# Perceiver block with a routed feed-forward stage: other part bounds, and the routing work moved inside the piece loop

## The chip, the cores and the metric

The kernel runs on one core of a Trainium2 chip. The metric is the device time of one execution in microseconds (us), lower is better. A measurement of this kernel tells differences of about half a per cent from no change.

## The reference, cut to what matters

The input `x` has 32 x 64 = 2048 rows (tokens) of 128 numbers. Three blocks follow each other; each normalises its input and adds its output to `x`. The first is attention over a context, the second a scan along the sequence. The third is the one that the change touches:

```python
def layer(xt, router, W1, W2):            # W1 (16,128,512), W2 (16,512,128)
    probs = softmax(xt @ router)          # 16 experts
    w, idx = max(probs), argmax(probs)
    out = 0
    for i in range(16):
        h = silu(xt @ W1[i]) @ W2[i]
        out += where(idx == i, w, 0)[:, None] * h
    return out
xt = layernorm(x)
for router in routers:                    # 4 layers, one router each
    xt = layer(xt, router, W1, W2)        # no residual between them
x = x + xt
```

Only the chosen expert of a row counts, so a layer is a sort of the rows by expert, a product with each expert's weights, and a decision for the next layer that needs the finished rows of this one.

## The kernel before, in words

Every engine has its own program, written out by hand in one order, and semaphores tie the programs together. Nothing is scheduled at run time; an instruction that waits holds up all that stands behind it on its engine.

Attention and scan take the first 185 us. Then come four layers. A layer has 16 tiles of 128 sorted rows and works through PIECES = 31 pieces; a piece is one tile with one expert (a tile that holds the border between two experts is visited twice). `piece_steps` runs step(i) for i = 0 to 32 on each of TensorE (PE), ScalarE (ACT) and VectorE (DVE), and the three are pipelined:

- PE in step i: for i < 16 it transposes input tile i (L904); it multiplies piece i - 1 by W1 (L915, 8 matmul records); in the layers that route (the first three of the four) it transposes the finished tile i - 18 (L883); it multiplies piece i - 2 by W2 (L930, 8 records); and it computes the finished tile's router logits (L851). Two operands are chosen at run time: a register is loaded from `piece_tile` or `piece_expert` (`entry`, L223) for each.
- ACT in step i: copies the W1 of piece i (L587), copies transposed inputs (L590), takes tanh for piece i - 1 (L596), copies the transposed finished tile (`evac_yT`, L575).
- DVE in step i: makes h of piece i - 1 from the tanh (L1300), then adds piece i - 2 with its weight into the finished rows `yrows` (L1310, which counts up `y_ready`).

The transpose of finished tile t (`transpose_y`) waits until pieces 0 to t + 15 are in `yrows`. So the transpose of step i + 1 needs the L1310 of step i.

The next layer's routing is done in five parts of the 16 tiles (PARTS). For a part whose last tile is z - 1, `ending(i - k)` picks the step: `largest` (maximum logit, L1155 and L1159, DVE) at i = z - 1 + 18; `exponentials` (ACT, L557, one instruction a tile) and `choose` and `weigh` (DVE, L1167 to L1179, seven small instructions, most waiting for the one before) at 19; `ranks` (PE, L834 and L847) at 20; `put` (DVE, L1194 to L1197), which gives the rows their places and counts up `place_ready`, at 21. What falls behind step 32 is written out after the loop. On GpSimd (POOL), `scatter_rows` issues one indirect DMA a tile (L389) as soon as its part has places, and `gather_rows` of the next layer (L406) starts when all scatters have landed and the first sources are known. In layer 0, gather t waits for the transpose of tile t - 4.

After the loop DVE computes the next layer's tables (`begin_layer`), while PE runs matmuls that nothing reads (`stay_warm`, L764).

The DRAM buffer `expert_rows` is filled with zeros once, by 16 DMAs of 1056 KB from SP's queue (L251, `clear_region`). Twelve go out during the scan; the last four wait in layer 0 for the 14th input transpose (`xT_mm`). The first scatter needs all 16.

Of the kernel before, what the change touches and what calls it, by code (L numbers as in the profile page):

```python
# [22 lines left out]
def perceiver_block(nc, x, ctx, mask, Wq, bq, Wk, bk, Wv, bv, Wo, bo, A, Wb, bb, Wc, bc, Wd, bd,  # L23
# [8 lines left out]
    NT = N // P  # L32
# [7 lines left out]
    PC = 32  # L40
    FC = FF // P
    FIRST = 4
    PARTS = [(0, 4), (4, 8), (8, 11), (11, 14), (14, 16)]
    QUARTERS = [(4 * q, 4 * q + 4) for q in range(4)]
    assert D == P and T == P and S * 2 == P and NG == 4 and E == 16 and L % 2 == 0

# [12 lines left out]
    with ExitStack() as stack:  # L59
# [180 lines left out]
        @block.sync  # L240
        def _(sp):
            sp.dma_start(xs[:, 0:FIRST, :], x_t[:, 0:FIRST, :]).then_inc(s["x_first_loaded"], 16)
            def load_ctx(t, u, first, last):
                if t >= 2:

                    wait_alone(sp, s["tr_done"], t - 1)
                sp.dma_start(cx[:, u, :, :], ctx_t[:, ds(t * BT, BT), :]).then_inc(ctx_loaded[u], 16)

            def clear_region(e):

                sp.dma_start(region[e * N:(e + 1) * N, :].rearrange("(p k n) d -> p k (n d)", p=P, k=4),  # L251
                             zero_rows[:].unsqueeze(1).broadcast_to([P, 4, 4 * ROW])) \
                    .then_inc(s["region_cleared"], 16)

            load_ctx(0, 0, True, False)
            for dst, src in attention_weights:
                sp.dma_start(dst, src).then_inc(s["w_loaded"], 16)
            load_ctx(1, 1, True, False)
            sp.dma_start(xs[:, FIRST:NT, :], x_t[:, FIRST:NT, :]).then_inc(s["x_loaded"], 16)
            sp.wait_ge(s["consts_pool"], 1)  # L260
            for dst, src in later_weights:
                sp.dma_start(dst, src).then_inc(s["later_loaded"], 16)
            for t in range(2, NT):
                load_ctx(t, t % 2, False, False)
                for e in ([2 * t - 4, 2 * t - 3] if t < 4 else [t]):
                    sp.dma_start(w1[:, e * FF:(e + 1) * FF], W1[e]).then_inc(s["w1_loaded"], 16)
                    sp.dma_start(w2[:, e * FF:(e + 1) * FF].rearrange("p (c d) -> p c d", c=FC),
                                 W2[e].rearrange("(c p) d -> p c d", p=P)).then_inc(s["w2_loaded"], 16)
            sp.wait_ge(s["zeros_ready"], 1)
            sp.wait_ge(s["x_updated"], NT)  # L270
            for e in range(E - 4):
                clear_region(e)
            sp.wait_ge(s["x2_ready"], 4)
            sp.dma_start(out_t, xs[:]).then_inc(s["x2_stored"], 16)
            sp.wait_ge(s["xT_mm"], NT - 2)
            for e in range(E - 4, E):
                clear_region(e)
            sp.wait_ge(s["x2_stored"], 16)
# [168 lines left out]
        def _(act):  # L447
# [129 lines left out]
            def one_layer(layer):  # L577
                routes = layer + 1 < L
                act.wait_ge(s["pieces_ready"], layer + 1)

                def step(i):
                    if i < PIECES:

                        e = entry(piece_expert, i, mybir.EngineType.Activation, E - 1)
                        if i >= 2:
                            act.wait_ge(s["h_mm"], layer * PIECES + (i - 1))
                        a.copy(w1_piece[:, i % 2, :], w1[:, ds(e * FF, FF)]).then_inc(s["w1_staged"], 1)  # L587
                    if i < NT:
                        act.wait_ge(s["xT_mm"], layer * NT + (i + 1))
                        a.copy(xT[:, i * P:(i + 1) * P], banks[i % 2][:, 0:P]).then_inc(s["xT_evac"], 1)  # L590
                    if 0 <= i - 1 < PIECES:
                        j = i - 1
                        act.wait_ge(s["h_mm"], layer * PIECES + (j + 1))
                        if j >= 2:
                            act.wait_ge(s["h_ready"], layer * PIECES + (j - 1))
                        a.activation(th[:, j % 2, :], banks[2 + j % 2][:, :], ACT.Tanh, scale=0.5) \  # L596
                            .then_inc(s["tanh_done"], 1)
                    if routes and 0 <= i - 18 < NT - 1:
                        evac_yT(layer, i - 18)
                    if routes:  # L600
                        for b in ending(i - 19):
                            exponentials(layer + 1, b)

                piece_steps(step)
                if routes:
                    evac_yT(layer, NT - 1)
                    exponentials(layer + 1, 4)
# [7 lines left out]
        def _(pe):  # L615
# [252 lines left out]
            def one_layer(layer):  # L868
# [26 lines left out]
                def step(i):  # L895
# [24 lines left out]
                        last.then_inc(s["h_mm"], 1)  # L920
                    if routes and 0 <= i - 18 < NT - 1:
                        transpose_y(i - 18)
                    if 0 <= i - 2 < PIECES:
                        j = i - 2
                        e = entry(piece_expert, j, mybir.EngineType.PE, E - 1)
                        pe.wait_ge(s["h_ready"], count(j + 1))
                        if j >= 2:
                            pe.wait_ge(s["y_ready"], count(j - 1))
                        for c in range(FC):
                            last = mm(banks[6 + j % 2][:, 0:D], hh[:, j % 2, c * P:(c + 1) * P],  # L930
                                      w2[:, ds(e * FF + c * P, P)], start=(c == 0), stop=(c == FC - 1))
                        last.then_inc(s["y_mm"], 1)
                    if routes and 0 <= i - 18 < NT - 1:
                        logits_y(i - 18)
                    if routes:
                        for b in ending(i - 20):
                            ranks(r, b)

                piece_steps(step)
                if routes:  # L940
                    transpose_y(NT - 1)
                    ranks(r, 3)
                    logits_y(NT - 1)
                    ranks(r, 4)
                    stay_warm(banks[7], 34)
# [6 lines left out]
        def _(dve):  # L952
# [324 lines left out]
            def one_layer(layer):  # L1277
# [13 lines left out]
                def step(i):  # L1291
                    if layer > 0 and i + 2 < NT:
                        scale(layer, i + 2)
                    if 0 <= i - 1 < PIECES:
                        j = i - 1
                        dve.wait_ge(s["tanh_done"], count(j + 1))
                        if j >= 2:
                            dve.wait_ge(s["y_mm"], count(j - 1))

                        v.scalar_tensor_tensor(hh[:, j % 2, :], th[:, j % 2, :], 1.0, banks[2 + j % 2][:, :],  # L1300
                                               ALU.add, ALU.mult).then_inc(s["h_ready"], 1)
                    if 0 <= i - 2 < PIECES:

                        j = i - 2
# [7 lines left out]
                    if routes:  # L1312
                        for b in ending(i - 18):
                            largest(r, b)
                        for b in ending(i - 19):
                            choose(r, b)
                            weigh(r, b)
                        for b in ending(i - 21):
                            put(r, b)
                    elif 0 <= i - 17 < NT:  # L1320
                        finish(i - 17)

                piece_steps(step)
                if routes:
                    put(r, 3)
                    largest(r, 4)
                    choose(r, 4)
                    weigh(r, 4)
# [43 lines left out]
```

## Time and profile before

| | before |
|---|---|
| three runs, us | 561.51, 562.86, 564.89 |
| median, us | 562.86 |
| the profiled execution, us | 561.51 |
| its span, first to last instruction, us | 559.8 |
| busy share of the span: PE, DVE, ACT, POOL | 85%, 60%, 52%, 35% |
| mean granted TensorE clock | 0.952 of full |
| layers 0 to 3 begin their first pieces at about, us | 213, 305, 395, 487 |
| the output scatter ends the span, us | 525 to 555 |

A row of a timeline gives start, duration, engine, source line, operation, what it writes and reads; in square brackets stands how long the engine was idle before it and who released it. The ends of PE's matmuls are modelled.
### The profile page before, as it was taken

The numbers are of one execution on the slowest core, as the hardware profiler recorded it, in microseconds if no ns is written. First come the engines' busy times: TensorE is split into PE (matmuls) and PEld (weight loads), VectorE is DVE, ScalarE is ACT, GpSimd is POOL, SyncE is SP. The second block draws the span as 40 slices with busy tenths as digits, with TensorE's granted clock in tenths as the row PEclk, the third lists the DMA queues.
The fourth block names the chain that finished last, engine by engine and source line by source line (L and its number), as shares of the span: only waits on it lengthen the run. The fifth ranks groups of instructions, "written<-read, shape, count | busy, mean of one in ns | idle before, by whom it ended". The sixth has DMA issues, their size and how long they took to land.

```text
span 559.8 us, 16456 instructions
## 1 busy us (share of the span) xinstructions
PE 477.6 (85%) x5868; PEld 402.2 (72%) x5868; DVE 337.2 (60%) x912; ACT 292.5 (52%) x785; POOL 193.4 (35%) x238
## 2 busy tenths in 40 slices
PE   1689999999877887989878899987799997889991
PEld 1367777777646647979864899873599986389991
DVE  3468777777756784445556564566465554655671
ACT  1277767767755505646531565641465652156650
POOL 8233322331011006400246440235641034642485
PEclk9999999999998978999987999997999997799996
DMA  5552333110059941180011100001110001110133
GB/s 147 167 150 60 88 97 96 51 51 4 3 194 390 377 124 47 33 310 2 21 36 44 36 26 2 17 26 39 40 40 1 4 21 35 44 40 21 16 35 28
DMA packets 39052, 41.43 MB, mean 74 GB/s; under 512 B 5056, under 2 KB 26944, under 8 KB 38976
## 3 DMA queue, kind: packets, MB, share of 16 engines
q1 hardware_dynamic: 31024, 30.68, 16.7%
q0 software_dynamic: 5888, 8.63, 6.8%
q10 hardware_dynamic: 2064, 1.08, 0.7%
q8 instruction: 51, 0.84, 0.6%
q14 instruction: 25, 0.20, 0.1%
HBM read 16.65 MB, written 23.72 MB: 72 GB/s over the span
## 4 chain that ended last, share of the span: by engine, by line
PE 62%; DVE 13%; POOL 7%; ACT 6%; issue 6%; another core or an unknown queue 2%; DMA 2%; ACTq 0%; DVEq 0%; POOLq 0%
PE bank L915 17%; PE bank L930 17%; PE bank L710 6%; PE bank L691 5%; POOL out_dram L430 4%; PE bank L669 3%; DVE ppT L1045 2%; PE bank L851 1%; PE bank L663 1%; PE bank L904 1%; PE bank L650 1%; PE bank L639 1%; DMA xin<-expert_rows,source_i 1%; ACT ex L557 1%
## 5 line engine op out<-in xcount | busy, mean ns | idle before, releaser
L1300 DVE SCALAR_TENSOR_TENSOR pp<-pp,bank 128x512 f32<-128x512 f32 x124 | 85.3, 688 | 103.0 <-ACT pp L596 95.1
L930 PE MATMUL bank<-w,pp 128*128 x992 | 137.2, 282 | 11.6 <-DVE pp L1300 6.2
L915 PE MATMUL bank<-vm,ppT 128*128 x992 | 137.0, 281 | 0.3
L930 PEld LDWEIGHTS bank<-w,pp 128*128 128x128 f32 x992 | 121.3, 193 | 20.2 <-issue 17.0
L596 ACT ACTIVATE pp<-bank 128x512 f32<-128x512 f32 x124 | 74.1, 598 | 110.4 <-PE bank L915 97.2
L915 PEld LDWEIGHTS bank<-vm,ppT 128*128 128x128 f32 x992 | 122.2, 194 | 1.3 <-issue 0.8
L587 ACT COPY ppT<-w 128x512 f32 x124 | 76.7, 619 | 33.2 <-DVE piece_tile L1264 18.9
L389 POOL DMA_INDIRECT expert_rows<-yrows,place_i x48 | 46.7, 972 | 129.5 <-DVE place_i L1197 117.7
L492 ACT ACTIVATE pp<-bank,nmax 128x128 f32<-128x128 f32 x256 | 67.8, 424 | 0.0
L406 POOL DMA_INDIRECT xin<-expert_rows,source_i x48 | 46.0, 959 | 41.8 <-PE bank L904 30.2
L1310 DVE SCALAR_TENSOR_TENSOR yrows<-bank,wpiece,yrows 128x128 f32 x124 | 43.1, 347 | 21.0 <-PE bank L930 12.8
L764 PE MATMUL bank<-trib,onesb 128*128 128x512 bf16 x186 | 50.8, 438 | 0.0
L1030 DVE TENSOR_REDUCE nmax<-bank 128x4 f32<-128x512 f32 x64 | 41.0, 684 | 11.4 <-PE bank L669 11.4
L331 POOL TENSOR_TENSOR qm<-qT,own_head 128x256 f32<-128x256 f32 x32 | 18.9, 613 | 83.3 <-ACT kT L482 83.3
L691 PE MATMUL bank<-ident,pp 128*128 128x128 f32 x256 | 40.8, 282 | 7.3 <-DVE ppT L1045 5.8
L764 PEld LDWEIGHTS bank<-trib,onesb 128*128 128x128 bf16 x186 | 20.1, 111 | 26.5 <-issue 11.7
L691 PEld LDWEIGHTS bank<-ident,pp 128*128 128x128 f32 x256 | 27.4, 141 | 14.7 <-ACT pp L492 9.1
L500 ACT COPY ppT<-bank 128x512 f32<-128x512 f32 x32 | 18.9, 589 | 33.6 <-PE bank L691 33.6
L406 POOL DMA_INDIRECT xin<-token_rows,source_i x16 | 15.5, 969 | 49.6 <-DVE source_i L1244 38.4
L430 POOL DMA_INDIRECT out_dram<-yrows,token_i x16 | 25.0, 1560 | 16.2 <-DVE yrows L1288 11.6
L1045 DVE COPY ppT<-bank 128x512 f32<-128x512 f32 x32 | 20.7, 686 | 9.7 <-PE bank L710 9.4
L590 ACT COPY vm<-bank 128x128 f32<-128x128 f32 x64 | 17.1, 267 | 17.3 <-issue 9.4
(205 smaller groups left out, 633.5 us busy)
## 6 DMA issues: line engine op xcount, KB each, us to landing
expert_rows<-zero_rows SPq DMA_DIRECT2D x16, 1056.0 KB, 11.3
w<-in_L_ffn_W_dram SPq DMA_DIRECT2D x32, 256.0 KB, 3.5
cx<-in_ctx_dram SPq DMA_DIRECT2D x16, 128.0 KB, 2.6
token_rows<-yrows ACTq DMA_DIRECT2D x1, 1056.0 KB, 6.9
out_dram<-xs SPq DMA_DIRECT2D x1, 1024.0 KB, 14.1
xs<-in_x_dram SPq DMA_DIRECT2D x1, 768.0 KB, 5.7
expert_rows<-yrows,place_i POOLq DMA_INDIRECT x48
xin<-expert_rows,source_i POOLq DMA_INDIRECT x48, 2.5
```

The source lines that it names most:

```text
L389: g.indirect_dma_start(out=region, out_offset=bass.IndirectOffsetOnAxis(ap=place_i[:, t:t + 1], axis=0), in_=yrows[(r + 1) % 2][:, t, :], ...
L406: g.indirect_dma_start(out=xin[:, t, :], out_offset=None, in_=token_rows if layer == 0 else region, in_offset=bass.IndirectOffsetOnAxis(ap ...
L430: g.indirect_dma_start(out=out_rows, out_offset=bass.IndirectOffsetOnAxis(ap=token_i[:, t:t + 1], axis=0), in_=yrows[0][:, t, 0:D], in_off ...
L492: last = a.activation(pp[:, r, k * T:(k + 1) * T], banks[r][:, k * T:(k + 1) * T], ACT.Exp, bias=nmax[:, r, k:k + 1], scale=1.0)
L587: a.copy(w1_piece[:, i % 2, :], w1[:, ds(e * FF, FF)]).then_inc(s["w1_staged"], 1)
L596: a.activation(th[:, j % 2, :], banks[2 + j % 2][:, :], ACT.Tanh, scale=0.5) \
L691: last = nc.tensor.transpose(bank[:, k * P:(k + 1) * P], pp[:, r, k * P:(k + 1) * P], ident[:])
L764: mm(bank[:, :].rearrange("p (k t) -> p k t", k=4), onesb[:], trib[:].unsqueeze(1).broadcast_to([P, 4, P]), start=True, stop=True)
L915: last = mm(banks[2 + j % 2][:, c * P:(c + 1) * P], w1_piece[:, j % 2, c * P:(c + 1) * P], xT[:, ds(tile_of[j] * P, P)], start=True, stop= ...
L930: last = mm(banks[6 + j % 2][:, 0:D], hh[:, j % 2, c * P:(c + 1) * P], w2[:, ds(e * FF + c * P, P)], start=(c == 0), stop=(c == FC - 1))
L1300: v.scalar_tensor_tensor(hh[:, j % 2, :], th[:, j % 2, :], 1.0, banks[2 + j % 2][:, :], ALU.add, ALU.mult).then_inc(s["h_ready"], 1)
L1310: v.scalar_tensor_tensor(sorted_tile, banks[6 + j % 2][:, 0:D], wpiece[:, j:j + 1], sorted_tile, ALU.mult, ALU.add).then_inc(s["y_ready"], 1)
```

## The change

The part bounds become 4, 3, 3, 3, 3 tiles. The loop steps of `exponentials`, `choose`, `weigh` and `ranks` keep their distance to a part's last tile, but their position within a step changes, and `put` comes one step earlier. `ranks(r, 3)` and `put(r, 3)` now fall into the loop; in place of the first stand two matmuls that nothing reads. The last four clears wait for the 8th instead of the 14th input transpose.

```diff
-    PARTS = [(0, 4), (4, 8), (8, 11), (11, 14), (14, 16)]
+    PARTS = [(0, 4), (4, 7), (7, 10), (10, 13), (13, 16)]
...
-            sp.wait_ge(s["xT_mm"], NT - 2)
+            sp.wait_ge(s["xT_mm"], NT // 2)
             for e in range(E - 4, E):
                 clear_region(e)
...  ScalarE, step(i): behind the input copy, ahead of the tanh
+                    if routes:
+                        for b in ending(i - 19):
+                            exponentials(layer + 1, b)
                     if 0 <= i - 1 < PIECES:
...
                     if routes and 0 <= i - 18 < NT - 1:
                         evac_yT(layer, i - 18)
-                    if routes:
-                        for b in ending(i - 19):
-                            exponentials(layer + 1, b)
...  TensorE, step(i): between the transpose of y and W2's products
                     if routes and 0 <= i - 18 < NT - 1:
                         transpose_y(i - 18)
+                    if routes:
+                        for b in ending(i - 20):
+                            ranks(r, b)
                     if 0 <= i - 2 < PIECES:
...
                     if routes and 0 <= i - 18 < NT - 1:
                         logits_y(i - 18)
-                    if routes:
-                        for b in ending(i - 20):
-                            ranks(r, b)

                 piece_steps(step)
                 if routes:
                     transpose_y(NT - 1)
-                    ranks(r, 3)
+                    stay_warm(banks[7], 2)
                     logits_y(NT - 1)
                     ranks(r, 4)
...  VectorE, step(i): behind h (L1300), ahead of the sum into yrows (L1310)
+                    if routes:
+                        for b in ending(i - 19):
+                            choose(r, b)
+                            weigh(r, b)
+                        for b in ending(i - 20):
+                            put(r, b)
                     if 0 <= i - 2 < PIECES:
...
                     if routes:
                         for b in ending(i - 18):
                             largest(r, b)
-                        for b in ending(i - 19):
-                            choose(r, b)
-                            weigh(r, b)
-                        for b in ending(i - 21):
-                            put(r, b)
...
                 piece_steps(step)
                 if routes:
-                    put(r, 3)
                     largest(r, 4)
                     choose(r, 4)
                     weigh(r, 4)
```

## Rows read from the trace of the kernel before

**Rows 1.** The page: busy time and share, and the chain that ended last, by engine.
```profile
PE 477.6 (85%) x5868; PEld 402.2 (72%) x5868; DVE 337.2 (60%) x912; ACT 292.5 (52%) x785; POOL 193.4 (35%) x238
...
PE 62%; DVE 13%; POOL 7%; ACT 6%; issue 6%; another core or an unknown queue 2%; DMA 2%; ACTq 0%; DVEq 0%; POOLq 0%
```

**Rows 2.** Windows: stretch, length, busy by engine, then granted clock, DMA share, GB/s.
```profile
344.00:362.00 18.00, 17.94 (x157) 16.80 (x157) 9.94 (x29) 10.99 (x29) 2.00 (x2) 1.00 0.02 5
...
237.50:250.20 12.70, 10.13 (x78) 8.87 (x75) 5.00 (x10) 6.17 (x13) 1.47 (x1) 1.00 0.90 339
...
465.00:470.00 5.00, 2.68 (x15) 2.11 (x16) 2.16 (x8) 1.53 (x5) 0.21 (x2) 0.84 0.04 14
```

**Rows 3.** Timeline of PE in layer 1, steps 22 and 23.
```profile
350.26 1.14 PE L915 MATMUL bank<-vm,ppT 128*128 x8
...
353.52 0.27 PE L883 MATMUL bank<-ident,yrows 128*128 128x128 f32 x1
353.69 1.15 PE L930 MATMUL bank<-w,pp 128*128 x8
```

**Rows 4.** Timeline of ACT in the same stretch, step 22 and the next copy.
```profile
351.44 0.60 ACT L596 ACTIVATE pp<-bank 128x512 f32<-128x512 f32 x1 [1.04 <-PE bank L915]
...
352.08 1.15 ACT L557 ACTIVATE ex<-bank,nmx,xin 128x16 f32<-128x16 f32 x4
353.08 0.65 ACT L587 COPY ppT<-w 128x512 f32 x1
```

**Rows 5.** Timeline of DVE in the same stretch, then a part of three tiles.
```profile
350.96 0.17 DVE L1159 TENSOR_TENSOR nmx<-nmx,xin 128x4 f32<-128x4 f32 x1
352.07 0.69 DVE L1300 SCALAR_TENSOR_TENSOR pp<-pp,bank 128x512 f32<-128x512 f32 x1 [0.94 <-ACT pp L596]
...
353.26 0.22 DVE L1167 TENSOR_REDUCE mx<-ex 128x4 f32<-128x64 f32 x1 [0.18 <-ACT ex L557]
...
354.69 0.17 DVE L1179 SCALAR_TENSOR_TENSOR yrows<-mx,sm 128x4 f32<-128x4 f32 x1
354.77 0.69 DVE L1300 SCALAR_TENSOR_TENSOR pp<-pp,bank 128x512 f32<-128x512 f32 x1
355.38 0.34 DVE L1310 SCALAR_TENSOR_TENSOR yrows<-bank,wpiece,yrows 128x128 f32 x1
...
371.49 0.20 DVE L1167 TENSOR_REDUCE mx<-ex 128x3 f32<-128x48 f32 x1
...
372.87 0.16 DVE L1179 SCALAR_TENSOR_TENSOR yrows<-mx,sm 128x3 f32<-128x3 f32 x1
```

**Rows 6.** Timeline of layer 1 where PE waits for a sum into yrows.
```profile
363.75 0.35 DVE L1310 SCALAR_TENSOR_TENSOR yrows<-bank,wpiece,yrows 128x128 f32 x1 [1.52 <-remote]
...
364.16 0.33 PE L883 MATMUL bank<-ident,yrows 128*128 128x128 f32 x1 [1.00 <-DVE yrows L1310]
364.72 1.15 PE L930 MATMUL bank<-w,pp 128*128 x8 [0.23 <-issue]
...
365.15 0.60 ACT L596 ACTIVATE pp<-bank 128x512 f32<-128x512 f32 x1 [1.95 <-remote]
```

**Rows 7.** Timeline of DVE and POOL behind layer 1's last piece.
```profile
379.88 0.35 DVE L1310 SCALAR_TENSOR_TENSOR yrows<-bank,wpiece,yrows 128x128 f32 x1 [1.05 <-PE bank L930]
...
382.60 0.21 DVE L1194 TENSOR_TENSOR rk<-bank,ohb 128x48 f32<-128x48 f32 x1 [0.92 <-PE bank L847]
...
385.97 0.17 DVE L1197 CAST place_i<-place 128x2 int32<-128x2 f32 x1
...
388.61 0.96 POOL L389 DMA_INDIRECT expert_rows<-yrows,place_i  x1 [0.30 <-issue]
391.68 0.99 POOL L406 DMA_INDIRECT xin<-expert_rows,source_i  x1 [2.10 <-DVE source_i L1206]
```

**Rows 8.** PE's register loads (ns min/median/max), and the 8th input transpose of layer 0.
```profile
L223 PEldq TENSOR_LOAD <-piece_tile x124: 296/302/1034, 210.1 to 543.1; - x124
...
226.08 0.27 PE L904 MATMUL bank<-ident,xin 128*128 128x128 f32 x1
```

## The prediction

> **What bounds the kernel now.** I read the page first, then the windows, then PE, ACT and DVE side by side over one routing part. The page [rows 1] shows PE busy 85% of the span and 62% of the chain that ended last; DVE has 13% of the chain. An average doesn't tell whether a stage has slack, so I took the windows [rows 2]: from 344 to 362, inside layer 1's steps with routing, PE is busy 17.94 of 18.00 us at clock 1.00. There a microsecond that PE waits is a microsecond of the kernel, in each of the three layers that route. DVE and ACT are busy 10 to 11 of these 18 us; they have time, but what counts is when one result comes. PE's transpose of the finished tile (L883) in step i + 1 needs the sum into yrows (L1310) of step i. That is the thread that the change pulls at.
>
> **The moved decision.** A part's exponentials now go ahead of the tanh, and choose and weigh go between h (L1300) and that sum. All of it lands in front of the L1310 on which PE's next transpose waits. Layer 1, part 0, step 22, four tiles, by today's rows:
>
> - The maxima are ready at 350.96 + 0.17 = 351.13 [rows 5], so the exponentials start at 351.15. They hold ACT from 352.08 to 353.08, 1.00 us [rows 4]. The tanh goes at 352.15, not 351.44: 0.71 late.
> - h (L1300) goes at 352.07 + 0.71 = 352.78 [rows 5].
> - choose starts one L1300 later. Two DVE starts of which the first is an L1300 are 0.61 apart (354.77 and 355.38), so 353.39.
> - From choose's first start to weigh's last start is 354.69 - 353.26 = 1.43 us [rows 5]: 354.82.
> - The L1310 follows. Its register load begins when the instruction ahead of it starts; the same 0.61 us is the shortest pitch to an L1310 that a row shows, so it starts at 355.43.
> - A transpose that waits for it starts 0.41 later (363.75 and 364.16) [rows 6]: 355.84. Today it starts at 353.52 [rows 3]. PE loses 2.32 us.
> - When that transpose has waited, PE's W2 products start 0.56 behind it (364.16, 364.72), and 0.17 when it hasn't (353.52, 353.69) [rows 3, 6]: their register load begins only once the transpose is off. Another 0.39 us.
>
> With three tiles the exponentials hold ACT for three quarters of it, 0.75 (tanh 0.46 late), and choose to weigh takes 372.87 - 371.49 = 1.38 [rows 5]. That gives 352.53, 353.14, 354.52, 355.13, 355.54: 2.02 us, and 0.39. The decisions fall in steps 22, 25, 28 and 31. Before step 32 the 0.39 is paid today already. A layer therefore costs 2.71 + 2 x 2.41 + 2.02 = 9.55 us, and three layers 28.7.
>
> Bounds for the 12 stalls: below, the stall is what outlasts the slack of today if the seven small instructions overlap better, and the 0.61 falls to 0.1; 1.4 us each, 17. Above, 2.7 each, 32. I take 28.7, since every piece of it is a row of the same instructions.
>
> **What goes away in the loop.** Today the decision stands behind the sum and holds up only the next h (354.77, right behind weigh's 354.69) [rows 5]. That h is needed a step and a half later. It costs between 0 and 0.6 us a layer; I take 0.3, in all -1.
>
> **The tail.** From the start of the last sum (379.88) to the last place (385.97) is 6.09 us [rows 7]. Part 3's choose, weigh and put stand in it, with a wait of 0.92 for its ranks. They leave: largest(4) then waits only for the last tile's transpose, copy and logits, about 1.5 us behind the sum instead of 3.3. Three tiles instead of two give 0.25 back in the exponentials and about 0.15 in choose and put. The last place, done 6.26 behind the sum's start today (385.97 + 0.17), comes 1.4 us sooner, at 4.86. POOL, though, then has three scatters behind it, not two. By its pitch of 1.27 (0.96 and 0.30 idle) the last starts at 379.88 + 4.86 + 0.27 + 2.54, 7.67 behind the sum, where it is 8.73 today (388.61). The gather follows the last scatter by 3.07 (391.68) [rows 7]: -1.06 a layer, -3.2. Bounds: 0, if the 0.92 of waiting falls on the last logits instead, and -4.2. PE's two unread matmuls lie beside the copy by ACT. ranks(3), some 17 small matmuls, now stands ahead of the last W2 products: +0.3 a layer, +0.9. The other ranks cost PE the same on either side of L930, and put lies beside L930's 1.15 us.
>
> **The scatters.** A few microseconds into a run of scatters, PE's results come late. The sum at 363.75 and the tanh at 365.15 waited 1.52 and 1.95 us for nothing the profile names, and PE's last ranks are late by 0.92 [rows 6, 7]. A layer has two runs of four and one of five today, afterwards one of four and four of three. Runs of three should delay less, and partly while PE already waits for the sum. I take 1.1 us off a layer, -3.3; bounds 0 and -5.
>
> **The clears.** The eighth transpose is at 226.08 [rows 8] and today's trigger is about 11.4 us later, so four clears run from 226.4 to about 238.4, no longer from 238 to 250. Under them PE is busy 10.13 of 12.70 us [rows 2], because its register loads, of which a step has two, take up to 1034 ns instead of 302 [rows 8]. The new place has the same loads a step and as full a PE, so the cost moves along: 0. Bounds -0.5 and +3, the latter if gathers 11 to 15, issued in this stretch, come late. They are issued four transposes ahead of their use. By the Trainium skill, "DMA: Bandwidth & Descriptors", Queues, rings and completion order, an engine takes turns between its queues, packet by packet; by this rule the gathers share with the clears and stay inside that lead, and the term is 0. No row of before has gathers beside clears.
>
> **The sum.** 28.7 - 1 - 3.2 + 0.9 - 3.3 + 0 = +22.1 us. The profiled execution took 561.51 us (span 559.8 and 1.7 around it), which gives 583.6; the median of the runs shown is 1.35 higher, 585.0. I forecast 584.
>
> **Rivals.**
>
> 1. *Faster: the sum isn't late.* If DVE had room between h and L1310, only the tail would count: -3.2 and perhaps the -3.3 of the scatters, about 558. For it: DVE is busy only 9.94 of 18 us [rows 2]. It decides from the point where the added time is below the slack: today's sum starts about 0.65 behind the L1300 of 352.07 and ends near 353.07, and the transpose starts at 353.52; about 0.4 us. The insertion is five times that. Chance 7%.
> 2. *The clock falls.* With stalls of 2 us PE is busy about 6.8 of 9.2 us in three steps, 74%. At 80% (237.5 to 250.2) [rows 2] the clock stays 1.00; at 2.68 of 5.00 busy (465 to 470) it is granted 0.84. Where a scatter's delay and a stall meet, at the end of the loop, that is near. Products at half clock take twice as long; two to five us a layer more: 584 + 6 to 15, about 593. By the Trainium skill, "TensorE: Matmul & The Clock Gate", HAM oscillation, PE that waits between bursts is throttled again and again; by this rule, too, the time would be about 593. The 80% stretch speaks against it. Chance 12%.
> 3. *Half is absorbed.* PE's late results beside scatters and the new waits coincide, since places come earlier, or the L1310 starts closer behind weigh: 17 instead of 28.7, about 572. Chance 15%.
> 4. *The clears delay the gathers.* If a gather must wait for all that SP has queued, up to 12 us, less the lead of four steps: +3 to +5 once, about 588. Chance 3%.
> 5. *Nothing in sum.* The stall is real, but one part in three only: 12 x 0.7 - 7, about 564. Chance 3%.
>
> The forecast itself has 60%. All but the first and the fifth are slower by over 0.5% (2.8 us, about what a measurement of this kernel can tell from no change): 90%; within 0.5% 3%; faster 7%. The forecast's own range is 578 to 591. Down to rival 3 and up to rival 2, it becomes 569 to 596.
>
> **What would show it.** In the trace after: an L883 in steps 23, 26, 29 and 32 of each routing layer that waits 1 to 2 us, released by DVE yrows L1310; L1167 directly behind L1300, and L1310 behind L1179; L557 ahead of L596; a shorter way from the last L1310 to the first L406 (11.8 us today, about 10.7 after); clears from 226 with PE's idle time beside them; clock 1.00 in the loop. It is wrong if these L883 hardly wait (rival 1), or if a step without a decision is longer than today's 2.3 us (rival 2).

## The result, and the profile after

| | before | after |
|---|---|---|
| median, us | 562.18 | 587.88 |
| runs, us | 560.49 to 564.89 (4) | 586.32 to 591.73 (4) |
| ratio, 95% interval | | 1.0462 [1.0393, 1.0533] |
| the profiled execution, its span, us | 561.51, 559.8 | 582.74, 581.0 |
| mean granted clock | 0.952 | 0.930 |

The kernel is 4.6% slower. The forecast was 584, with 578 to 591 as its own range. The profiled execution, for which the sum was made (583.6), took 582.74; it is the quickest seen of this kernel, 0.6% below the lowest of the four runs. In the experiments below a median is over all executions and a ratio over those of the faster state alone; one of weigh_back's four (582.19 us) was in the slower one.

The page of the kernel after: busy time, granted clock in 40 slices, the chain that ended last, and the group of the waiting transpose.

```profile
PE 492.7 (85%) x5865; PEld 417.4 (72%) x5865; DVE 337.3 (58%) x912; ACT 294.8 (51%) x785; POOL 193.6 (33%) x238
...
PEclk9999999999898789998877999896899989799996
...
PE 57%; DVE 16%; POOL 8%; issue 7%; ACT 7%; DMA 3%; DVEq 1%; ACTq 0%; POOLq 0%
...
L883 PE MATMUL bank<-ident,yrows 128*128 128x128 f32 x48 | 15.4, 320 | 20.6 <-DVE yrows L1316 20.6
```

Two shares hide what happened: PE is busy 85% of the span, as before [rows 1]. But its busy time grew by 15 us although the work is the same: some of it ran at the lower clock. And the chain moved from PE (62 to 57%) to DVE (13 to 16%) and ACT. The waits of PE, total us, times, longest, before and then after (L1310 has become L1316):

```profile
PE bank L883 <- DVE yrows L1310: 5.1, 8, 1.6
```
```profile
PE bank L883 <- DVE yrows L1316: 20.6, 15, 2.3
```

Fifteen waits: the twelve decisions, 1.33 to 2.33 us each, and one of 0.32 behind the last piece of each layer. The first decision of layer 1 (step 22, answering to [rows 3, 4, 5]) in the timeline after:

```profile
359.57 1.14 PE L915 MATMUL bank<-vm,ppT 128*128 x8
...
360.26 0.17 DVE L1159 TENSOR_TENSOR nmx<-nmx,xin 128x4 f32<-128x4 f32 x1
...
360.46 1.13 ACT L557 ACTIVATE ex<-bank,nmx,xin 128x16 f32<-128x16 f32 x4 [0.72 <-DVE nmx L1159]
...
361.47 0.60 ACT L599 ACTIVATE pp<-bank 128x512 f32<-128x512 f32 x1
...
362.11 0.69 DVE L1300 SCALAR_TENSOR_TENSOR pp<-pp,bank 128x512 f32<-128x512 f32 x1 [1.68 <-ACT pp L599]
...
362.29 0.40 PE L851 MATMUL bank<-rt,yT 128*128 128x16 f32 x2 [0.41 <-ACT yT L575]
...
362.71 0.21 DVE L1167 TENSOR_REDUCE mx<-ex 128x4 f32<-128x64 f32 x1
...
364.14 0.17 DVE L1179 SCALAR_TENSOR_TENSOR yrows<-mx,sm 128x4 f32<-128x4 f32 x1
364.70 0.35 DVE L1316 SCALAR_TENSOR_TENSOR yrows<-bank,wpiece,yrows 128x128 f32 x1 [0.39 <-issue]
...
365.11 0.33 PE L883 MATMUL bank<-ident,yrows 128*128 128x128 f32 x1 [1.44 <-DVE yrows L1316]
...
365.72 1.15 PE L933 MATMUL bank<-w,pp 128*128 x8
366.85 2.04 PE L915 MATMUL bank<-vm,ppT 128*128 x8
```

From L915 to the transpose it is 5.54 us, where it was 3.26 (350.26 to 353.52) [rows 3]: 2.28 late; the working said 2.32. Each stage stands where it was put: the tanh behind the exponentials, the chain of 1.43 us (362.71 to 364.14), the sum 0.56 behind weigh, PE 0.41 behind the sum. The wait at L883 is shorter than the lateness (1.44 of 2.28) because PE also stands 0.41 ahead of the logits (L851), for a copy of yT that the exponentials and the tanh hold up, and because products that else overlap don't. The last row shows what the sum left out: the L915 after the stall takes 2.04 us instead of 1.14, at the lower clock.

### The profile page after: what moved, and what is told of

Same layout as the page of the kernel before. It is cut to its first block, busy times and chain, and to the rows that moved or that the text cites. A ratio compares the mean times of both kernels' runs of the same rounds, so it can differ in the third digit from the quotient of the medians.

```text
span 581.0 us, 16450 instructions
## 1 busy us (share of the span) xinstructions
PE 492.7 (85%) x5865; PEld 417.4 (72%) x5865; DVE 337.3 (58%) x912; ACT 294.8 (51%) x785; POOL 193.6 (33%) x238
## 4 chain that ended last, share of the span: by engine, by line
PE 57%; DVE 16%; POOL 8%; issue 7%; ACT 7%; DMA 3%; DVEq 1%; ACTq 0%; POOLq 0%
PE bank L933 17%; PE bank L915 14%; PE bank L710 6%; PE bank L691 4%; POOL out_dram L430 4%; PE bank L669 3%; DVE pp L1300 2%; ACT pp L599 2%; DVE ppT L1045 2%; DVE yrows L1316 2%; PE bank L663 1%; DMA xin<-expert_rows,source_i 1%; PE bank L650 1%; PE bank L639 1%; PE bank L883 1%
## 5 line engine op out<-in xcount | busy, mean ns | idle before, releaser
L933 PE MATMUL bank<-w,pp 128*128 x992 | 143.0, 290 | 4.4 <-issue 2.3
L915 PE MATMUL bank<-vm,ppT 128*128 x992 | 140.5, 286 | 0.1
L933 PEld LDWEIGHTS bank<-w,pp 128*128 128x128 f32 x992 | 127.7, 201 | 10.1 <-issue 7.4
L915 PEld LDWEIGHTS bank<-vm,ppT 128*128 128x128 f32 x992 | 125.5, 198 | 1.1 <-issue 0.6
L389 POOL DMA_INDIRECT expert_rows<-yrows,place_i x48 | 46.6, 972 | 150.4 <-DVE place_i L1197 140.3
L587 ACT COPY ppT<-w 128x512 f32 x124 | 76.6, 618 | 35.6 <-DVE piece_tile L1264 31.6
L1316 DVE SCALAR_TENSOR_TENSOR yrows<-bank,wpiece,yrows 128x128 f32 x124 | 43.1, 347 | 24.4 <-PE bank L933 18.9
L764 PE MATMUL bank<-trib,onesb 128*128 128x512 bf16 x192 | 53.0, 438 | 0.0
L1030 DVE TENSOR_REDUCE nmax<-bank 128x4 f32<-128x512 f32 x64 | 41.0, 684 | 11.4 <-PE bank L669 11.4
L883 PE MATMUL bank<-ident,yrows 128*128 128x128 f32 x48 | 15.4, 320 | 20.6 <-DVE yrows L1316 20.6
L575 ACT COPY yT<-bank 128x128 f32<-128x128 f32 x48 | 12.8, 267 | 29.7 <-PE bank L883 29.7
```

The costliest lines, as they stand in the source:

```text
L389: g.indirect_dma_start(out=region, out_offset=bass.IndirectOffsetOnAxis(ap=place_i[:, t:t + 1], axis=0), in_=yrows[(r + 1) % 2][:, t, :], ...
L764: mm(bank[:, :].rearrange("p (k t) -> p k t", k=4), onesb[:], trib[:].unsqueeze(1).broadcast_to([P, 4, P]), start=True, stop=True)
L915: last = mm(banks[2 + j % 2][:, c * P:(c + 1) * P], w1_piece[:, j % 2, c * P:(c + 1) * P], xT[:, ds(tile_of[j] * P, P)], start=True, stop= ...
L1316: v.scalar_tensor_tensor(sorted_tile, banks[6 + j % 2][:, 0:D], wpiece[:, j:j + 1], sorted_tile, ALU.mult, ALU.add).then_inc(s["y_ready"], 1)
```

## Where the time lies, step by step

The distance from one transpose of a finished tile to the next is a step's length. Worked out from the starts of L883 in layer 1, in us (columns: from step 18, 19, ... to the next; the last is the loop from first to last):

| kernel | 18 | 19 | 20 | 21 | 22 | 23 | 24 | 25 | 26 | 27 | 28 | 29 | 30 | 31 | 32 | all |
|---|---|---|---|---|---|---|---|---|---|---|---|---|---|---|---|---|
| before | 2.67 | 2.27 | 2.28 | 2.31 | 2.28 | 2.48 | 2.44 | 2.27 | 3.45 | 3.34 | 2.23 | 2.27 | 3.25 | 2.76 | 2.28 | 38.6 |
| after | 2.67 | 2.28 | 2.27 | 2.27 | 4.57 | 3.58 | 2.89 | 4.18 | 2.74 | 2.28 | 4.18 | 2.75 | 2.28 | 4.19 | 3.51 | 46.6 |
| decision_only | 2.68 | 2.27 | 2.27 | 2.31 | 4.58 | 4.13 | 2.41 | 2.27 | 4.58 | 4.12 | 2.54 | 4.19 | 4.55 | 1.84 | 3.52 | 48.3 |
| weigh_back | 2.67 | 2.28 | 2.27 | 2.27 | 3.97 | 4.34 | 2.23 | 4.61 | 4.05 | 2.22 | 4.00 | 2.74 | 2.34 | 4.02 | 2.88 | 46.9 |
| decision_back | 2.67 | 2.28 | 2.27 | 2.27 | 2.28 | 3.55 | 2.44 | 3.58 | 3.58 | 2.40 | 3.08 | 3.25 | 2.41 | 2.72 | 4.22 | 43.0 |
| before_spread | 2.67 | 2.28 | 2.27 | 2.27 | 2.28 | 2.48 | 2.45 | 2.27 | 2.28 | 2.76 | 2.31 | 2.27 | 2.88 | 1.83 | 2.28 | 35.6 |

Read it so: 2.27 is a full PE. A decision of four tiles makes 4.57 (2.30 more) and the next step 2.74 where the clock is full (0.47 more); one of three tiles 4.18 (1.91 more), then 2.74. Before, the long steps (26, 27, 30, 31) lie beside the runs of scatters, and the row of before_spread, below, is without them.

In the loops of the three layers the kernel after is 11.4, 8.1 and 7.0 us longer, 26.5 in all. From the last transpose to the next layer's first gather it is 1.4 shorter. The rest of the difference of 21.2 between the spans (2.5 ahead of the first gather, -4.5 from the first gathers to the first L883s, -1.8 in the last layer) doesn't repeat as a whole in the other kernels with this order; I lay it to the single executions, which is not shown.

## Experiments

There are twelve. A ratio is to the kernel before, timed side by side with it, with its 95% interval.

### Which part of the decision costs

**decision_only**, the kernel before with nothing but the decision moved:

```diff
+                    if routes:
+                        for b in ending(i - 19):
+                            exponentials(layer + 1, b)
                     if 0 <= i - 1 < PIECES:
...
                                                ALU.add, ALU.mult).then_inc(s["h_ready"], 1)
+                    if routes:
+                        for b in ending(i - 19):
+                            choose(r, b)
+                            weigh(r, b)
                     if 0 <= i - 2 < PIECES:
```

> The kernel before with only the decision moved: exponentials ahead of the tanh, choose and weigh ahead of the sum; old part bounds (4, 4, 3, 3, 2), old ranks, put and clears. Theory 'the late sum': three decisions a layer have a transpose behind them (steps 22, 26, 29), 2.32 + 2.32 + 2.02 + 3 x 0.39 = 7.8 us a layer, three layers 23.5, so 582 to 590 us, about 585; the fourth falls in step 32 where no L883 of the loop follows. Rival 'parts, ranks, put or clears': no more than 570.

Measured: 583.63, 1.0323 [1.0273, 1.0373]. 3.2% slower by this edit alone, with all scatters, parts and clears as before. The stall is there: 4.58 in steps 22 and 26, and 4.19 in 29.

**decision_back**, the kernel after with that part undone: the exponentials stand again behind the copy of yT, and

```diff
-                        for b in ending(i - 19):
-                            choose(r, b)
-                            weigh(r, b)
                         for b in ending(i - 20):
                             put(r, b)
...
                             largest(r, b)
+                        for b in ending(i - 19):
+                            choose(r, b)
+                            weigh(r, b)
```

> The changed kernel with exponentials back behind the tanh and yT copy, and choose and weigh back behind the sum into yrows (L1310 of before). New part bounds, early ranks, early put and the earlier clears stay. Theory 'the late sum' (PE's next transpose waits for the sum that the decision now precedes): the whole loss of the loop goes and the shorter tail stays, so 555 to 563 us, about 560; no L883 waits above 0.5 us in steps 23, 26, 29 outside a run of scatters; clock 1.00 in the loop. Rival 'parts, ranks, put or clears cost the time': it stays at 580 to 590. Rival 'the lower clock is a cost of its own, not a result of the waits': dips to half clock inside the loop remain and the time is above 565.

Measured: 571.75, 1.0141 [1.0083, 1.0199]. Most of the loss goes, but not all: my expectation of 560 missed by 12 us. The waits of PE in this kernel, and the moment in the timeline:

```profile
PE bank L834 <- DVE ohb L1171: 9.4, 12, 2.0
...
PE bank L883 <- DVE yrows L1313: 3.8, 9, 0.5
```
```profile
367.01 0.21 DVE L1171 SCALAR_TENSOR_TENSOR ohb<-nth,eq 128x48 bf16<-128x48 f32 x1
...
367.27 0.19 PE L834 MATMUL bank<-ohb,onesb 128*128 128x32 bf16 x1 [0.44 <-DVE ohb L1171]
...
367.85 1.15 PE L933 MATMUL bank<-w,pp 128*128 x8 [0.30 <-issue]
```

The transposes hardly wait now; instead the ranks, which the change has put ahead of the W2 products, wait for a choice made behind the sum. Of the 12 waits only nine lie in the loop, three a layer, of 0.36 to 0.56 us, 4.1 in all; part 2's ranks don't wait. The other three, 5.4 us, are those of the last part behind the loop, and the kernel after has them too (5.4, 3, 2.0). The waits are the smaller part of the price. parts_old_order, below, is this kernel with ranks and put back in their old places: its three loops are 12.5 us shorter (38.3, 38.4, 38.7 against 42.9, 43.0, 42.1) and its median is 558.12. So early ranks and an early put without an early choice cost some 12 us; how much each costs, and how much the scatters that they bring forward, was not separated.

**choose_back**, choose and weigh behind the sum, the exponentials still ahead of the tanh.

> The changed kernel with choose and weigh back behind the sum, but the exponentials still ahead of the tanh. Splits the delay of the sum: by my working the exponentials make the tanh 0.46 to 0.71 us late, which the slack of about 0.4 us between sum and transpose and the wait of the logits for the yT copy turn into 0.1 to 0.4 us a part, 1 to 5 us in all above the kernel with both moved back; so 561 to 566 us. If the exponentials alone carry the loss (rival), it stays above 575.

Measured: 569.46, 1.0086 [1.0055, 1.0118], no more than decision_back. The ranks wait in the same places (8.4 us, 12 times, of which 3.0 in nine waits of the loop). Step 22, with four tiles of exponentials ahead of the tanh, is 2.97 instead of 2.28, step 23 gives 0.28 of it back (3.27 for 3.55), and with three tiles step 25 is 3.66 for 3.58: the exponentials' place alone costs next to nothing.

**weigh_back**, weigh alone behind the sum:

```diff
                             choose(r, b)
-                            weigh(r, b)
...
                             largest(r, b)
+                        for b in ending(i - 19):
+                            weigh(r, b)
```

> The changed kernel with weigh alone (three of the seven DVE instructions: L1177 to L1179) back behind the sum; choose stays ahead of it. Theory 'the late sum': the insertion is shorter by 354.69 - 354.10 = 0.6 us (starts of weigh's and choose's last instruction in the trace of before), and with it each of twelve waits: -7 us against 587.9, about 581. If any work between h and sum costs the same (a fixed price of the wait), no change.

Measured: 577.82, 1.0214 [1.0164, 1.0265]. The first stall falls from 4.57 to 3.97: 0.60 for the three instructions of weigh. A stall of three tiles takes 3.62 at clock 1.00 (step 28 of layers 0 and 2), not 4.18. By the medians this is 10 us under the kernel after, not the 7 expected; its clock in the loop is also higher in two of the three layers (below). Ahead of the sum, each small dependent instruction is paid by PE.

### Single terms

**clears_only**, the kernel before with the clears' trigger at the 8th transpose:

```diff
-            sp.wait_ge(s["xT_mm"], NT - 2)
+            sp.wait_ge(s["xT_mm"], NT // 2)
```

> The kernel before with only the last four clears moved to the eighth input transpose. Theory: the register loads of PE are slowed in the new place as in the old one, 0 +- 1 us, about 562. Rival 'gathers come late beside the clears': +3 to +5 us. Rival 'the place before was the costly one': -2 us or more, as the changed kernel's first stage of layer 0, 41.5 us instead of 43.6, may hint.

Measured: 562.88, 0.9978 [0.9941, 1.0015]: the term is 0, and a delay of the gathers (rival 4) is out. Windows of this kernel (stretch, length, busy of PE, PEld, DVE, ACT, POOL, clock, DMA share, GB/s):

```profile
226.00:238.70 12.70, 10.49 (x79) 9.23 (x79) 5.19 (x10) 6.89 (x15) 3.75 (x4) 1.00 1.00 367
```

PE is busy 10.49 of 12.70 us under the clears at the new place, 10.13 at the old one [rows 2]. The loss has moved along with them.

**dve_load_early**, the kernel after, with DVE's register load for the sum taken at the top of the step:

```diff
+                    if 0 <= i - 2 < PIECES:
+                        tile_of = entry(piece_tile, i - 2, mybir.EngineType.DVE, NT - 1)
                     if 0 <= i - 1 < PIECES:
...
                         j = i - 2
-                        tile_of = entry(piece_tile, j, mybir.EngineType.DVE, NT - 1)
```

> The changed kernel, with one edit: DVE loads the register of L1310 (L1316 in the changed kernel) at the top of its step, ahead of h, instead of right ahead of the sum. Theory 'the late sum': the sum then follows weigh by 0.1 us instead of 0.56 (364.14 to 364.70 in the trace of the changed kernel), the waiting transposes come 0.45 us sooner, twelve times: -5.4 us against the changed kernel's 587.9, about 582.5 (580 to 585). If the length of PE's waits is set by something else (late results beside scatters, the lower clock), the time stays within 1.5 us.

Measured: 581.66, 1.0310 [1.0242, 1.0378]: 6 us less than the kernel after by the medians, and the intervals don't overlap; the two profiled executions differ by only 0.5 us (spans 580.5 and 581.0). Its timeline:

```profile
362.76 0.17 DVE L1179 SCALAR_TENSOR_TENSOR yrows<-mx,sm 128x4 f32<-128x4 f32 x1
362.96 0.35 DVE L1317 SCALAR_TENSOR_TENSOR yrows<-bank,wpiece,yrows 128x128 f32 x1
```

The sum starts 0.20 behind weigh, not 0.56. That gap was the register load, queued behind the chain on DVE. The waits at L883 fall from 20.6 to 16.4 us, but only step 22 is shorter in full (4.20 for 4.57 in all three layers). Step 25 is longer (4.43, 4.46 and 4.38 for 4.18), since its tanh comes late, as in the next kernel.

**pe_load_early**, the same for PE's `piece_expert`, ahead of the transpose.

> The changed kernel, with one edit: PE loads the register of the W2 products ahead of the transpose of y instead of behind it. My term of 0.39 us behind each waited transpose: if it is real in the changed kernel, -0.39 x 9 = -3.5 us, about 584.4. If the small rank matmuls between transpose and products hide the load already (the gap from L883 to L933 is 0.61 us with the ranks in it), -1 us or nothing.

Measured: 585.43, 1.0406 [1.0344, 1.0468], not to be told from the kernel after. The W2 products now start 0.37 behind the waiting transpose (365.37 to 365.74) instead of 0.61, and a plain step falls from 2.27 to 2.23, but the three-tile stalls rise: 5.16, 4.65 and 4.64 in layer 1 for 4.18. In the first of them the tanh comes late:

```profile
369.08 1.14 PE L915 MATMUL bank<-vm,ppT 128*128 x8
...
371.30 0.97 POOL L389 DMA_INDIRECT expert_rows<-yrows,place_i  x1 [0.30 <-issue]
...
371.69 0.60 ACT L599 ACTIVATE pp<-bank 128x512 f32<-128x512 f32 x1 [0.86 <-PE bank L915]
```

It starts 1.47 us behind the modelled end of the L915 ahead of it, and the whole decision is late with it. POOL is then in a run of four scatters (367.41 to 371.30), as beside the late results of the kernel before. So this fits the scatters, but no run took them away here, and what carries the delay is open.

### The runs of scatters

The sum credited shorter runs with 1.1 us a layer on the strength of delays that nothing in the profile names [rows 6, 7]. Five kernels bear on it.

**parts_old_order**, the kernel before with the new bounds, the early clears, and ranks(3) in the last step of the loop; every order within a step as before.

> The kernel before with the new part bounds and the earlier clears; exponentials, decision, ranks and put where they stood within a step (put at 21), ranks of part 3 in the loop's last step, and the two unread matmuls in the tail. In the kernel with only the decision moved back, PE waited 9.4 us for DVE's one-hot rows (ohb) in 12 places: early ranks need an early decision. With the ranks behind the logits again that wait should go: 564.6 - 1 (tail) - 1 (fewer, shorter scatter runs), 559 to 564 us, about 562. Rival 'three-tile parts are themselves slower' (one decision more inside the loop, step 31): 566 or above.

Measured: 558.12, 0.9895 [0.986, 0.993]. The change's own parts are worth 1% when the decision stays behind the sum.

**parts_loads**, that with both register loads early.

> The kernel of parts_old_order with both register loads early (DVE's for the sum ahead of h, PE's for the W2 products ahead of the transpose). In that kernel the sum rarely follows an instruction closely, and PE seldom waits at the transpose, so 0 to -2 us against it, about 561. If a load early in the step lengthens the path of h, up to +2 us.

Measured: 556.53, 0.9876 [0.9822, 0.9931].

**before_spread**, the kernel before, with the scatters of one part held apart, one a step:

```diff
 for t in range(a, z):
+    if t > a and z + 19 + (t - a) <= PIECES:
+        pool.wait_ge(s["y_ready"], (r - 1) * PIECES + z + 19 + (t - a))
     g.indirect_dma_start(...)
```

> The kernel before, with the scatters of a part spread: behind its first, each waits for one more sum into yrows, so one scatter goes out a step instead of one every 1.27 us. Theory of the scatter term: PE's late results come beside runs of scatters; spread, the waits 'remote' of ACT and DVE inside the loop go (16.5 us in all in the trace of before, partly beside each other), the way from the first to the last L883 falls from 38.6 to about 37 us, and the kernel gains 3 to 5 us, to 559 to 561. If the late results have another cause, the waits stay and the time is 562 to 566.

Measured: 554.42, 0.9841 [0.9798, 0.9884]: 8 us, where I had expected 3 to 5. In the step table 26, 27, 30 and 31 are shorter by 1.17, 0.58, 0.37 and 0.93. The three loops are 11.2 us shorter, but from a layer's last transpose to the next gather it is 13.25, 13.26 and 12.04 instead of 11.45, 11.39 and 11.15: scatters held back in the loop bunch behind it, and 4.6 us of the gain are lost. The waits that end on nothing the profile names, in the kernel before:

```profile
ACT pp L596 <- remote: 9.4, 4, 3.5
...
DVE yrows L1310 <- remote: 7.1, 4, 2.4
```

and, of before_spread, POOL's timeline in layer 1 (the spacing is 2.3 to 2.6 us, 1.27 in a run) and the same kind of wait, none of which now lies in the loop:

```profile
359.23 0.98 POOL L391 DMA_INDIRECT expert_rows<-yrows,place_i  x1 [0.30 <-issue]
361.49 0.97 POOL L391 DMA_INDIRECT expert_rows<-yrows,place_i  x1 [1.28 <-DVE yrows L1312]
364.12 0.97 POOL L391 DMA_INDIRECT expert_rows<-yrows,place_i  x1 [1.66 <-DVE yrows L1312]
```
```profile
DVE rk L1196 <- remote: 5.4, 3, 1.9
...
ACT pp L598 <- remote: 1.7, 1, 1.7
```

**after_spread**, the same edit in the kernel after.

> The changed kernel with its scatters spread in the same way. My prediction put the scatter runs of the changed kernel at 1.1 us a layer less than those of the kernel before, so that some 2.4 us a layer would be left to win; the trace of the changed kernel has no wait 'remote' of ACT or DVE in the loop at all. If the runs still cost there, -5 us or more against 587.9. If the new waits for the sum had already swallowed them, within 2 us of it, 586 to 590. The clock's dips in the loop should stay in either case.

Measured: 588.05, 1.0407 [1.0376, 1.0437]; no gain, and the profile of the kernel after has no wait of this kind on ACT or DVE to begin with. That the delays of [rows 6, 7] run out while PE stands at its stalls fits, but was not shown by itself.

**parts_loads_spread**, parts_loads with the scatters apart.

> The kernel of parts_loads with the same spreading. If the scatter term is real, 1 to 4 us under parts_loads' 556.5, about 554, and the four waits 'remote' of ACT (12.1 us there) go; otherwise 556 to 558.

Measured: 550.45, 0.9755 [0.9718, 0.9792]. This beats both kernels, 2.4% under the one before. It keeps the change's bounds, its clears and ranks(3) in the loop, and leaves the decision behind the sum. The four waits of ACT on nothing named, which I expected to go, fell only from 12.1 to 7.3 us. Three of them are one a layer, in step 29, which takes 4.23 to 4.25:

```profile
363.01 0.97 POOL L391 DMA_INDIRECT expert_rows<-yrows,place_i  x1 [0.95 <-DVE yrows L1314]
364.28 0.97 POOL L391 DMA_INDIRECT expert_rows<-yrows,place_i  x1 [0.30 <-issue]
365.56 0.97 POOL L391 DMA_INDIRECT expert_rows<-yrows,place_i  x1 [0.30 <-issue]
...
367.28 0.60 ACT L598 ACTIVATE pp<-bank 128x512 f32<-128x512 f32 x1 [1.86 <-remote]
```

The last scatter of part 0 has met the first two of part 1: three at the old pitch, and a late tanh behind them. An estimate of what is left there is the step's excess over a plain one, 4.23 - 2.23 = 2.0 us a layer.

## The clock

Mean granted clock from the transpose of step 22 to that of step 31, by windows, layers 0, 1 and 2:

| kernel | decision | clock |
|---|---|---|
| before, clears_only, parts_old_order, parts_loads, before_spread, parts_loads_spread, decision_back | behind the sum | 1.00 in all 21 stretches |
| choose_back | behind, exponentials early | 1.00, 1.00, 0.88 |
| after | ahead | 0.84, 0.94, 0.89 |
| decision_only | ahead | 0.89, 0.85, 0.89 |
| weigh_back | choose ahead | 0.94, 0.89, 0.94 |
| dve_load_early | ahead | 0.84, 0.89, 1.00 |
| pe_load_early | ahead | 0.80, 1.00, 1.00 |
| after_spread | ahead | 0.94, 0.89, 0.85 |

Two windows of the kernel after, one ahead of layer 1's first decision and one right behind its stall:

```profile
350.00:358.00 8.00, 7.76 (x66) 7.25 (x65) 3.98 (x8) 4.33 (x11) 0.00 (x0) 1.00 0.00 0
365.00:373.00 8.00, 7.75 (x55) 7.28 (x55) 3.05 (x11) 3.67 (x11) 3.94 (x4) 0.79 0.10 34
```

In both PE is busy 97% of the time, but in the second it gets through 55 records instead of 66. A busy share doesn't show a slow clock. The stretch costs 28.3 us at 1.00 in dve_load_early and 32.2 at 0.84 (same code, layers 2 and 0); in pe_load_early 28.6 at 1.00 and 34.2 at 0.80. That is 2.4 to 2.8 us per tenth of clock, and for the kernel after, with 0.33 below 1.00 over the three layers, 8 to 9 us. Behind these windows comes the loop's last step. It runs at 0.50, 0.50 and 0.63 in the kernel after and takes 3.50, 3.51 and 3.14 us; parts_old_order, also with ranks(3) in it, takes 2.27 to 2.28 at 1.00. Layer 1, after and then parts_old_order:

```profile
394.18:397.69 3.51, 3.18 (x28) 3.02 (x29) 0.93 (x4) 0.27 (x1) 1.21 (x2) 0.50 0.00 0
```
```profile
377.63:379.91 2.28, 2.01 (x27) 1.73 (x28) 1.54 (x8) 0.27 (x1) 1.92 (x2) 1.00 0.18 59
```

With these steps the clock costs some 11 us. The kernel before isn't free of it: in layer 2 its last step runs at 0.50 and takes 3.22, behind a sum that had waited 2.43 us for nothing the profile names (466.14), beside a run of scatters; so a fall can follow a wait of another kind too. Rival 2's mechanism is real, and inside the 6 to 15 us that it was given; its total of 593 wasn't reached because other terms were off the other way. By the Trainium skill, "TensorE: Matmul & The Clock Gate", HAM oscillation, PE that waits between bursts of products is throttled again and again. The runs agree in that 15 of the 18 stretches with an early choice are below 1.00. They don't agree that it must be so: layers 1 and 2 of pe_load_early have waits of 1.3 us and more and stay at 1.00. Which stalls bring a fall is open.

## Why the prediction came out, term by term

| term, us | predicted | in the profile after |
|---|---|---|
| 12 decisions | +28.7 | +28.3: (2.30 + 0.47) + 2 x (1.91 + 0.47) + 1.91 = 9.44 a layer |
| old place of the decision | -1 | not separated |
| scatter runs | -3.3 | taken as -11: loops of before less those of before_spread, 3.4 + 3.0 + 4.9, of which 0.9 is the low clock in the last step of layer 2 |
| the other ranks | 0 | taken as -3, not shown by itself: before_spread's loops still hold 1 us each above 15 steps of 2.27 and the longer first step; here the ranks stand in the step behind a stall, in the 0.47 |
| clock in the loop | none | +8 to +9 up to step 31, and most of the +2.4 of the last step (1.23, 1.23 and -0.08 against before) |
| ranks(3) in the loop, last step | +0.9 | about 0: 2.27 or 2.28 in parts_old_order, as in before; the price ahead of W2's products is in no run by itself |
| tail | -3.2 | -1.4 |
| clears | 0 | 0 (0.9978, within the error) |

The terms of the loop (28.3 - 11 - 3 + 8.5 + 2.4) make some 25 of the 26.5 us by which the loops are longer; single executions of one kernel differ by more than is missing. The -11 and -3 rest on the kernel before, not on a run that changes them in the kernel after.

- **The late sum**: right, from 2.32 (2.28 measured) to the 0.61 ahead of the sum (0.56) and the 0.39 behind the transpose (0.47 by the step, in which the ranks lie too). decision_only has it as well, without the rest of the change.
- **The scatters**: that runs of scatters delay PE's results was right, the size wrong. -3.3 should have been about -11; before_spread alone gained 1.6%. That is outside the bound of -5 too. I had priced the few waits that I had rows for. A table of the steps of the kernel before would have shown steps 26, 27, 30 and 31 longer than 2.27 by 1.18, 1.07, 0.98 and 0.49 in layer 1.
- **The clock**: the sum held it at 1.00 on the strength of one window at 80% busy [rows 2]. PE's idle time there is in many short gaps, and the row says nothing of single waits of 1.3 to 2.3 us. That step failed: "clock 1.00 in the loop" was among the signs named for the forecast, and the kernel after shows 0.84, 0.94 and 0.89 in its three stretches. The scatters and the other ranks, together about 11 below the sum, and the clock, about 11 above it, cancel each other. That the total came so near is luck; the stall itself is not.
- **"The other ranks cost PE the same on either side of L930"**: wrong as it stands. Without an early choice, early ranks and an early put cost 12.5 us in the loops (decision_back against parts_old_order). Beside an early choice the ranks don't wait in the loop; their price there was not taken by itself.
- **The tail**: half of the gain. In the timeline after, behind layer 1's last piece (answering to [rows 7]):

```profile
397.28 0.35 DVE L1316 SCALAR_TENSOR_TENSOR yrows<-bank,wpiece,yrows 128x128 f32 x1 [1.38 <-PE bank L933]
...
399.29 0.21 DVE L1155 TENSOR_REDUCE nmx<-bank 128x3 f32<-128x48 f32 x1 [1.66 <-PE bank L851]
...
402.53 0.17 DVE L1197 CAST place_i<-place 128x3 int32<-128x3 f32 x1
...
405.53 0.97 POOL L389 DMA_INDIRECT expert_rows<-yrows,place_i  x1 [0.30 <-issue]
...
408.58 0.99 POOL L406 DMA_INDIRECT xin<-expert_rows,source_i  x1 [2.09 <-DMA expert_rows<-yrows,place_i]
```

The last place is done 5.42 behind the sum's start, not 4.86: the logits come 2.01 behind it and not 1.5. The transpose there takes 0.48 us, at the lower clock. The gather is 11.30 behind the sum (11.80 before), 0.50 won for 1.06.

- **Rivals.** 1, the sum isn't late: out, by every row above. 2, the clock: true in kind, some 11 us, its total not reached because the scatters and ranks gave as much back. 3: true of the scatters' delays, not of the new stalls. 4: out. 5, a stall in one part of three: out; all twelve are there.

## What to carry to other kernels

Before work is moved ahead of an instruction, ask who on the full engine waits for that instruction's result: the idle share of its own engine (DVE 45% idle) says nothing of it. Small dependent instructions there are paid one by one (0.60 us a decision for three), and a load of a register in front of the waited instruction with them (0.36 us); hoist it. Write down the length of every step in the kernel before, since it shows losses (here the scatters') that no wait names, and there the better change was: a spacing on an idle engine, not an earlier decision.

## What the runs showed of the hardware

Behind runs of four scatters issued 1.27 us apart, PE's results reach ACT and DVE late: in the kernel before all eight waits that end on nothing the profile names (9.4 + 7.1 us, 1.5 to 3.5 each; an ordinary wait of ACT for L915 is 1.0) end 0.5 to 2.1 us after a run's last scatter started. With most scatters one a step they are gone from the loop, and that of layer 1 falls from 38.6 to 35.6 us; three at the old pitch bring one a layer back (parts_loads_spread). What carries the delay, descriptors, semaphores or a shared port, was not tried apart and stays open. Beside plain writes to DRAM at 339 GB/s, PE's register loads take up to 1034 ns for a median of 302 [rows 2, 8]; from 237 to 251 the median is 938.
